# Reordering the first layers of a two-layer attention and feed-forward kernel

### What does this kernel compute?

```python
x = x + L0_xattn(layernorm(x), ctx)    # softmax(q k^T) with q, k from ctx; mixes the rows of layernorm(x)
x = x + L0_ffn(layernorm(x))           # ternary weight: scale = mean|W|, clip(round(W / scale), -1, 1), bias
x = x + L1_xattn(layernorm(x), ctx, mask, Wq, Wk, Wv, Wo)   # 16 heads, 8 key heads
x = x + L1_ffn(layernorm(x))           # silu(gate) * up, 2 of 4 kept, down
```

### What does the change do?

Steps change places in three lists. The sum of magnitudes becomes a step of its own (W0_ABS) ahead of the matmul that adds it over partitions (W0_SUM). The context is split by halves of one 128-row block each (KC = 2), and a projection waits for each half. The flags of the ternary weight are made by VectorE and no longer by GpSimd. The normalisation of the first attention's probabilities multiplies by two columns (the reciprocal and a column of ones). In the first pair the pieces of the second batch's x are split in the first layers. The projection weights are loaded by ScalarE's queue; masks and x load earlier.

```diff
 def opening_order():
-        ("CTS", 0), ("CTS", 1), *k0, *k1, e0[0], e0[1], e0[2], r0[0], e0[3], r0[1], ("XS", 0, 0, 2), e1[0], r0[2],
-        e1[1], r0[3], ("XS", 0, 1, 0), ("ST", 0, 0), ("ST", 0, 1), e1[2], ("ST", 0, 2), ("ST", 0, 3), e1[3], r1[0], r1[1],
-        ("XS", 1, 0, 1), r1[2], r1[3], ("XS", 1, 1, 2),
+        ("CTS", 0), ("CTS", 1), ("XS", 0, 0, 2), *k0, *k1, e0[0], e0[1], ("XS", 0, 1, 0), e0[2], r0[0], e0[3], r0[1],
+        ("ST", 0, 0), r0[2], e1[0], r0[3], ("ST", 0, 1), e1[1], ("ST", 0, 2), e1[2], ("ST", 0, 3), r1[0], e1[3],
+        *r1[1:],
 def crossing_order():
-        ("CTS", 0), ("CTS", 1), ("HALVES", 1), *dn[0], ("XS", 0, 0, 2), ("XS", 0, 1, 0), *k0, *k1,
-        dn[1][0], e0[0], e0[1], dn[1][1], r0[0], e0[2], r0[1], e0[3], ("XS", 1, 0, 1), dn[1][2], r0[2], e1[0], r0[3], e1[1],
-        ("XS", 1, 1, 2), dn[1][3], ("ST", 0, 0), e1[2], ("ST", 0, 1), e1[3], ("ST", 0, 2), ("ST", 0, 3),
-        *r1,
+        ("CTS", 0), ("CTS", 1), ("HALVES", 1), *dn[0], *k0, ("XS", 0, 0, 2), *k1, ("XS", 0, 1, 0),
+        dn[1][0], *e0, dn[1][1], r0[0], e1[0], r0[1], e1[1], r0[2], e1[2], r0[3], e1[3], ("MASK",), ("XS", 1, 0, 1), dn[1][2],
+        ("ST", 0, 0), ("ST", 0, 1), r1[0], r1[1], ("XS", 1, 1, 2), dn[1][3], ("ST", 0, 2), ("ST", 0, 3), r1[2], r1[3],
 def first_layers_order(first):
-    ternary = [("W0_SUM",), *tiles("TERNARY", n=KD)] if first else []
+    if first:
+        opening = [("W0_ABS",), ("XS", 1, 0, 1), ("XS", 1, 1, 2), ("MASK",), *st[1]]
+        summed, ternary, before, behind = [("W0_SUM",)], tiles("TERNARY", n=KD), [("XP", 1)], []
+    else:
+        opening, summed, ternary, before, behind = [], [], [], [], [*st[1], ("XP", 1)]
-        *at[0], ("XP", 0), xm[0][0], st[0][0], xm[0][1], at[1][0], at[1][1], st[0][1], xm[0][2], at[1][2], at[1][3], st[0][2],
-        ("MASK",), xm[0][3], st[0][3], *st[1], ("LN", 0), ("XP", 1), xm[1][0], *ternary[0:1], ("BIAS", 0), st[1][0],
-        xm[1][1], *ternary[1:], st[1][1], xm[1][2], ("WK",), ("WV",), st[1][2], xt[0][0], xt[0][1], xm[1][3], st[1][3],
+        *at[0], ("XP", 0), *opening, xm[0][0], st[0][0], xm[0][1], *summed, at[1][0], at[1][1], st[0][1], xm[0][2], *ternary[0:1],
+        at[1][2], at[1][3], st[0][2], *ternary[1:2], *before, xm[0][3], st[0][3], ("LN", 0), *behind, xm[1][0],
+        ("WK",), ("WV",), *ternary[2:3], st[1][0], xm[1][1], *ternary[3:4], ("BIAS", 0), st[1][1], xm[1][2], st[1][2], xt[0][0], xt[0][1], xm[1][3], st[1][3],
...
     # SyncE, first pair
-                    sp.dma_start(wqk0_raw, wqk0_in).then_inc(setup_landed, 16)
-                    sp.dma_start(small[:, 6:8], bqk0_in).then_inc(setup_landed, 16)
                     load_ctx(pair, 0)
+                    sp.dma_start(small[:, 6:8], bqk0_in).then_inc(bqk_landed, 16)
                     load_ctx(pair, 1)
                     load_xt(pair, 0, 0, 2)
                     load_x(pair, 0)
-                    sp.wait_ge(ctx_split, 1)
+                    load_mask(pair)
+                    sp.wait_ge(ctx_split, KC)
                     load_xt(pair, 0, 1, 0)
-                    sp.wait_ge(ctx_split, 2)
+                    load_x(pair, 1)
+                    sp.wait_ge(ctx_split, 2 * KC)
                     load_xt(pair, 1, 0, 1)
                     sp.wait_ge(piece_split, 1)
                     load_xt(pair, 1, 1, 2)
-                    load_x(pair, 1)
...
     # GpSimd
-                        pool.tensor_scalar(w0_flag[:, i, :], w0_raw[:, i, :], ncut, None, ALU.is_lt).then_inc(flagged, 1)
...
-                            pool.tensor_scalar(prob[:, u, i, :], prob[:, u, i, :], srec[:, u, i:i + 1], None, ALU.mult)\
-                                .then_inc(norm_done, 1)
+                            pool.tensor_scalar(prob[:, u, i, :], prob[:, u, i, :], srec[:, u, i:i + 1],
+                                               ones[:, 0:1], ALU.mult, ALU.mult).then_inc(norm_done, 1)
...
     # ScalarE
-            act.wait_ge(setup_landed, 32)
+            act.dma_start(wqk0_raw, wqk0_in).then_inc(setup_landed, 16)
+            act.wait_ge(setup_landed, 16)
...
+                    elif op == "CTS":
+                        slot = f"piece{CTX_SLOT[e[1]]}"
+                        act.wait_ge(piece_landed[CTX_SLOT[e[1]]], cnt.value(slot, at[slot] + 16))
+                        for c in range(KC):
+                            nc.scalar.activation(ctx_t[0][:, e[1], c], ctx_raw[e[1]][:, c], ACT.Copy).then_inc(hi_done, 1)
...
     # VectorE
                         if pair == 0:
-                            dst, src = split_halves(e)
-                            low(dst, src, at["hi"], ctx_split)
+                            for c in range(KC):
+                                low(part(ctx_t, e[1], c), ctx_raw[e[1]][:, c], at["hi"] + c, ctx_split)
...
-                        dve.wait_ge(flagged, cnt.value("flag", at["flag"] + 1))
+                        V.tensor_scalar(w0_flag[:, i, :], w0_raw[:, i, :], ncut, None, ALU.is_lt).then_inc(dve_step, 1)
+                        dve.wait_ge(dve_step, cnt.value("step", at["step"] + 1))
```

More of the change, by code:

```diff
@@ L183 @@
     "MASK": {"step": 2}, "LN": {"xn": NT}, "XP": {"xp": NT}, "BIAS": {"biased": 1},
-    "W0_SUM": {"total": 1, "t": 1, "step": 2}, "TERNARY": {"flag": 1, "tern": 1},
+    "W0_ABS": {"total": 1}, "W0_SUM": {"t": 1, "step": 2}, "TERNARY": {"step": 1, "tern": 1},
     "WK": {"hi": 1, "w": 1, "qkv": 16}, "WV": {"hi": 1, "w": 1}, "WQ": {"hi": 1, "w": 1},
@@ L206, in moves @@
     if e[0] == "CTS":
-        return {"hi": 1, "cs": 1, f"piece{CTX_SLOT[e[1]]}": 16}
+        return {"hi": KC, "cs": KC, f"piece{CTX_SLOT[e[1]]}": 16}
     if e[0] == "XS":
@@ L373, in build @@
         stored = [sem("stored0"), sem("stored1")]
-        setup_landed, w0_landed, bias_landed = sem("setup_landed"), sem("w0_landed"), sem("bias_landed")
+        setup_landed, bqk_landed = sem("setup_landed"), sem("bqk_landed")
+        w0_landed, bias_landed = sem("w0_landed"), sem("bias_landed")
         setup_hi, setup_done, ident_done, dve_step = sem("setup_hi"), sem("setup_done"), sem("ident_done"), sem("dve_step")
-        total_done, flagged, ternary_done, bias_done = sem("total_done"), sem("flagged"), sem("ternary_done"), sem("bias_done")
+        total_done, ternary_done, bias_done = sem("total_done"), sem("ternary_done"), sem("bias_done")
         def run(eng, cnt, steps):
@@ L393, in run @@
                 steps(mlp_order(False, True, pair < PAIRS - 1), pair)
-        SPLITS = ("WK", "WV", "WQ", "WO", "WP", "XS", "CTS")
+        SPLITS = ("WK", "WV", "WQ", "WO", "WP", "XS")
         def split_halves(e):
@@ L408, in split_halves @@
                 return part(wo, e[1]), raw_o[:, e[1]]
-            if op == "CTS":
-                return part(ctx_t, e[1]), ctx_raw[e[1]]
             if op == "XS":
@@ L442, in load_x, with load_mask @@
                 sp.dma_start(x[:, b], x_rows[:, 2 * pair + b]).then_inc(x_landed[b], 16)
+            def load_mask(pair):
+                for b in range(2):
+                    sp.dma_start(mask_u8[:, b, :], mask_in[2 * pair + b:2 * pair + b + 1, :].to_broadcast([P, S]))\
+                        .then_inc(mask_landed, 16)
             def store_x(pair, b, half):
@@ L487, in _ @@
                     load_xt(pair, 0, 0, 2)
-                    sp.wait_ge(ctx_split, 2 * pair + 1)
+                    load_mask(pair)
+                    sp.wait_ge(ctx_split, (2 * pair + 1) * KC)
                     load_xt(pair, 0, 1, 0)
@@ L493, in _ @@
                     load_x(pair, 0)
-                    sp.wait_ge(ctx_split, 2 * pair + 2)
+                    sp.wait_ge(ctx_split, (2 * pair + 2) * KC)
                     load_xt(pair, 1, 0, 1)
@@ L501, in _ @@
                     load_x(pair, 1)
-                for b in range(2):
-                    sp.dma_start(mask_u8[:, b, :], mask_in[2 * pair + b:2 * pair + b + 1, :].to_broadcast([P, S]))\
-                        .then_inc(mask_landed, 16)
                 sp.wait_ge(piece_split, base + 3)
@@ L548, in _ @@
                                pattern=[[-1, P]], channel_multiplier=1).then_inc(ident_done, 1)
-            cnt = Counts(pool, ("stat", "rstd", "xn", "rs", "hi", "hs", "t"))
+            cnt = Counts(pool, ("stat", "rstd", "xn", "rs", "hi", "hs"))
             made = {}
@@ L564, in steps @@
                         pool.tensor_tensor(nmr[:, b], nmr[:, b], rstd[:, b], ALU.mult).then_inc(rstd_done, 1)
[L565 to L568, removed]
-                        pool.tensor_scalar(w0_flag[:, i, :], w0_raw[:, i, :], ncut, None, ALU.is_lt).then_inc(flagged, 1)
-                    elif op == "W0_SUM":
-                        made["cuts"] = at["t"]
                     elif op == "BIAS":
@@ L590, in steps @@
                                                any_valid[:, b:b + 1], ALU.mult, ALU.mult).then_inc(norm_done, 1)
-                    elif op in SPLITS and not (op == "CTS" and pair == 0):
+                    elif op == "CTS":
+                        if pair > 0:
```

(25 more changed lines are left out.)

### What does the profiler show before the change?

The page is one execution under the profiler, slowest core; times in us unless marked ns, Lnnn a source line. Parts: engine busy times, 40 slices in busy tenths (PEclk is TensorE's granted clock), DMA queues, the critical chain, the costliest instruction groups (busy, mean ns, idle before and its releaser), DMA issues.

```text
span 1643.2 us, 23620 instructions
## 1 busy us (share of the span) xinstructions
PE 1590.6 (97%) x7586; PEld 1303.4 (79%) x7586; DVE 957.7 (58%) x2035; ACT 768.3 (47%) x1484; POOL 631.7 (38%) x582
## 2 busy tenths in 40 slices
PE   6799999999999999999989999999999999999998
PEld 4577888888888788888867788888888887888886
DVE  4676666666566646434558665666666665634543
ACT  5355555555554642332255655555555554422321
POOL 5533323333332543532475333323323323633532
PEclk8899999999999999999989999999999999999999
DMA  4000100000100211201140001000001011201101
GB/s 176 26 20 33 33 0 32 32 0 32 32 13 1 77 56 35 77 33 44 39 164 2 19 33 33 31 1 32 32 0 32 13 39 52 77 26 52 64 1 52
DMA packets 18746, 63.41 MB, mean 39 GB/s; under 512 B 1920, under 2 KB 2432, under 8 KB 18560
## 3 DMA queue, kind: packets, MB, share of 16 engines
q1 hardware_dynamic: 18544, 61.61, 11.1%
q10 hardware_dynamic: 144, 1.05, 0.2%
HBM read 58.46 MB, written 4.19 MB: 38 GB/s over the span
## 4 chain that ended last, share of the span: by engine, by line
PE 85%; DVE 6%; ACT 4%; issue 2%; POOL 2%; DMA 0%; POOLq 0%; SPq 0%; ACTq 0%; DVEq 0%
PE bank L635 56%; PE bank L760 10%; PE bank L797 9%; PE bank L654 8%; PE bank L729 2%; DVE area L942 1%; ACT area L858 1%; DVE xn L1090 1%; ACT xn L878 1%; ACT area L908 1%; ACT prob L840 1%; DVE prob L1033 1%; POOL xt L594 0%; DVE x L1058 0%; POOL prob L586 0%
## 5 line engine op out<-in xcount | busy, mean ns | idle before, releaser
L635 PE MATMUL bank<-xt,area 128*128 128x512 f32 x2304 | 538.5, 390 | 1.8 <-DVE prob L1068 1.4
L635 PE MATMUL bank<-area 128*128 128x512 f32 x1968 | 530.5, 405 | 2.3 <-DVE area L942 1.4
L635 PEld LDWEIGHTS bank<-xt,area 128*128 128x128 f32 x2304 | 431.2, 188 | 92.8 <-DVE prob L1068 2.2
L635 PEld LDWEIGHTS bank<-area 128*128 128x128 f32 x1968 | 347.3, 189 | 64.8 <-DVE area L942 2.3
L589 POOL TENSOR_SCALAR prob<-prob,srec,any_valid 128x512 f32<-128x512 f32 x256 | 195.6, 769 | 505.4 <-DVE srec L1043 504.1
L942 DVE TENSOR_TENSOR area<-bank,area 128x512 fp32r<-128x512 f32 x400 | 272.2, 689 | 187.0 <-ACT area L858 178.3
L594 POOL TENSOR_TENSOR area<-raw,area 128x512 fp32r<-128x512 f32 (+2 forms) x146 | 228.0, 1581 | 170.0 <-ACT area L908 169.7
L840 ACT ACTIVATE prob<-prob,smin 128x512 f32<-128x512 f32 x256 | 185.0, 723 | 194.1 <-DVE smin L1033 194.1
L760 PE MATMUL bank<-area 128*128 128x512 f32 x768 | 219.0, 394 | 3.1 <-DVE area L942 3.1
L858 ACT ACTIVATE area<-bank 128x512 fp32r<-128x512 f32 x304 | 177.1, 588 | 95.6 <-PE bank L654 95.5
L599 POOL TENSOR_TENSOR area<-prob,area 128x512 fp32r<-128x512 f32 x64 | 110.7, 1760 | 226.5 <-ACT area L923 226.5
(11 more groups left out here) (77 smaller groups left out, 1128.0 us busy)
## 6 DMA issues: line engine op xcount, KB each, us to landing
raw<-in_L_ffn_w_gate_up SPq DMA_DIRECT2D x32, 512.0 KB, 3.3
raw<-in_L_xattn_Wqkv SPq DMA_DIRECT2D x16, 768.0 KB, 4.3
raw<-in_L_xattn_Wo SPq DMA_DIRECT2D x16, 512.0 KB, 3.3
raw<-in_L_ffn_w_down SPq DMA_DIRECT2D x16, 512.0 KB, 3.4
raw<-in_x_cols SPq DMA_DIRECT2D x8, 512.0 KB, 6.4
x<-in_x SPq DMA_DIRECT2D x4, 1024.0 KB, 5.6
out<-x SPq DMA_DIRECT2D x8, 512.0 KB, 2.8
raw<-in_ctx_cols SPq DMA_DIRECT2D x4, 512.0 KB, 3.7
```

The source lines that it names most:

```text
L635: last = nc.tensor.matmul(dst, w, m, start=(k, i) == (0, 0), stop=(k, i) == (len(pairs) - 1, 2))
```

### How fast was the old version?

| | before |
|---|---|
| median of 3 runs | 1645.18 us |
| profiled execution | 1644.99 us |
| its span | 1643.2 us |
| PE busy | 1590.6 us (97%) |
| DVE busy | 957.7 us (58%) |
| ACT busy | 768.3 us (47%) |
| POOL busy | 631.7 us (38%) |

### What did the forecast say?

TensorE, 97% busy over the span, was taken as the bound, so only its standing stretches could be won: 7 + 5 + 1.5 + 3 + 2.5 = 19 us, less 2 us, gives 17 us and 1628 us, range 1618 to 1640.

### Did it help?

The edit saved 1.1% of the run time.

The kernel after takes 1626.55 us (median of 4 runs, 1625.93 to 1628.11) against 1644.8 us before in the same runs: ratio 0.9892, 95% interval 0.988 to 0.9904, so 18.2 us faster. The span of the profiled execution goes from 1643.2 to 1626.2 us.

A forecast was written before the change was run, and what follows sets the result against it.

The forecast's parts named there:

- the start: Opening, first 100 us: the context in halves and its earlier load give about 1.5 us.
- GpSimd's probabilities: First 125 us: two-column normalisation and moved x pieces remove some 5 of TensorE's 6.5 us wait for probabilities.
- the clock: Behind the holes in the first 100 us: shorter holes win back half of the low granted clock's cost, 3 us.
- the crossing: Passage to the second pair of batches: two x copies move behind the projections, 2.5 us of TensorE's standing won.
- a later stage: Deduction from the summed gains: 2 us taken off for a later stage that finds its inputs no earlier.
- The late sum: First 125 us: moving the ternary weight's sum of magnitudes ahead wins back 7 of TensorE's 9.7 us wait.
- strongest way to the other side: Both pairs: ScalarE's x-piece wait and VectorE's flags and mask ahead of evictions put holes back, 1650 us; slower: chance 0.05.

### Why was the prediction right, and where its terms were wrong?

The forecast was 1628 us (1618 to 1640); measured were 1626.55 us. That it came so close is in part luck. Its sum was 6.5 us in the opening (1.5 us for the start, 5 us for GpSimd's probabilities), 10 us in the first layers (7 us for the sum of magnitudes, 3 us for the clock), 2.5 us at the crossing to the second pair, less 2 us for a later stage: 17 us. By the traces the opening gave 3.7 us, the first layers 13.6 us, the crossing nothing, and nothing was lost later. Too much in two places was made up by too little in the others.

**The main cause.** Some 13.6 of the 17 us that the traces differ by lie between the first attention's products and the first feed-forward. There, three things of the kernel before came only behind the first batch's normalisation, which ended at 57.5 us: the second batch's shift and then the sum of magnitudes, both on ScalarE, and the flags of the ternary weight on GpSimd, behind a bias addition of 5 us. Each engine works through its list in order, so that TensorE waited for whichever came last. With the new order of these layers alone (and what it needs: the flags on VectorE, masks and x loaded earlier) the kernel before took 1634.06 us, 11.4 us less (ratio 0.9935, 0.9919 to 0.9952), and the first feed-forward started 11.8 us earlier.

**The late sum, 7 of 9.7 us: the step that failed.** The prediction took the length of a wait for the price of its cause. With the sum alone moved ahead the kernel before took 1645.89 us (ratio 1.0006, 0.9997 to 1.0016): TensorE waited 11.3 us at later transposes, since VectorE stood at the ternary weight until the flags on GpSimd, behind the bias, ended at 68.8 us, hardly before the 69.3 us of the kernel before. With the ternary steps moved ahead too it took 1640.34 us; with the sum ahead, the ternary steps left in place and their flags given to VectorE it took 1642.81 us. Taking things back from the kernel after costs much: with the sum and the ternary steps back in their places it took 1637.26 us, with the mask, the second batch's statistics and its shift back 1634.56 us. These two cost 10.7 and 8.0 us, together more than the 13.6 us of the whole stretch, and the sum alone gains nothing: the chains run side by side, and most of the gain comes only when all of them have moved. The forecast's 7 us and the 3 us for the clock stood for what was 10.9 us of waiting and 2.6 us of clock; the 2 us taken off for a later stage were not lost.

**The clock, 3 us: right in size, not in place.** The forecast took half of two stretches of low clock. Behind the hole at the sum 24 matmuls took 8.22 us; without it 48 took 11.17 us, 2.6 us less for 24, and the granted clock from 60 to 70 us went from 0.62 to 1.00. The other stretch gave nothing: the first 24 matmuls of the first attention's products took 7.36 us before and 7.68 us after.

**GpSimd's probabilities, 5 us: right in kind, a little large.** The wait went from 6.5 to 2.4 us, of which 2.8 us at the first batch, in the opening, and 1.2 us at the second, which is in the 13.6 us above. With the multiplication by one column put back the first transposes started 3.1 us later, and the kernel took 1632.16 us. The wait at the first batch was then 5.64 us, no less than the 5.26 us before, though the x pieces of the second batch were out of the way: there the second column did it.

**The start, 1.5 us: 1.15 us by the traces** (first projection at 8.36, then 7.21 us); no run puts its edits back alone. The prediction's strongest way to the other side, that ScalarE would wait for an x piece ahead of the first projection's eviction, did not come about: in the kernel after the copy of the piece ended at 9.71 us, and ScalarE then stood 0.51 us until TensorE had made the projection. Nor did the flags and the mask on VectorE open a new hole: between the first attention's products and the first feed-forward TensorE waited 0.74 us in all.

**The crossing, 2.5 us: nothing.** The gain is 17.27 us at the first pair's feed-forward and 17.0 us at the end. TensorE's waits at the crossing were 4.32 + 2.92 + 1.61 us before, 8.85 us, and 5.55 + 0.83 + 1.06 + 0.70 + 0.67 us after, 8.81 us. The two x copies, 2.0 us, did leave ScalarE's way: from the last kept row to TensorE's next projection it was 4.06 us before and is 3.15 us now. But VectorE's comparing and choosing of the kept rows, on which the projections' evictions wait, grew from 13.1 us (809.57 to 822.69 us) to 15.3 us, and the first wait is 1.2 us longer than before. No run puts the crossing's order back alone; this is read from the traces. VectorE's timeline of the kernel after:

```profile
803.20 0.41 DVE L1118 TENSOR_TENSOR xn<-xn 128x512 bf16<-128x512 bf16 x1
803.54 0.68 DVE L1128 SCALAR_TENSOR_TENSOR prob<-xn,prob 128x512 f32<-128x512 bf16 x1
804.14 1.52 DVE L1121 TENSOR_TENSOR xn<-xn 128x512 bf16<-128x512 bf16 x1
805.58 2.35 DVE L1128 SCALAR_TENSOR_TENSOR prob<-xn,prob 128x512 f32<-128x512 bf16 x2
```

GpSimd's timeline of the kernel after, the split of the kept rows beside them:

```profile
803.75 3.03 POOL L600 TENSOR_TENSOR area<-prob,area 128x512 fp32r<-128x512 f32 x2 [2.02 <-ACT area L931]
```

The same two choices in VectorE's timeline of the kernel before:

```profile
821.41 1.28 DVE L1118 SCALAR_TENSOR_TENSOR prob<-xn,prob 128x512 f32<-128x512 bf16 x2
```

GpSimd's timeline of the kernel before:

```profile
820.68 6.83 POOL L599 TENSOR_TENSOR area<-prob,area 128x512 fp32r<-128x512 f32 x4 [2.36 <-ACT area L923]
```

A comparison of 0.41 us takes 1.52 us, and two choices that took 1.28 us before take 2.35 us, 2.2 us in all, while GpSimd subtracts beside them. In the kernel before GpSimd was the slower one: its four subtractions took 6.83 us, against 5.53 us in the kernel after. With the context split in one piece at the crossing the kernel took 1627.14 us, with 15.26 us of comparing and choosing, so it is not the number of GpSimd's context instructions. What tips the order was not settled; a shift of some tenths of a microsecond between the engines may do, and no run isolates it.

### What carries over to other kernels?

When an engine in order shows one long wait, look up when the next things that it needs are ready before pricing the wait: here 9.7 us of wait taken away came back as 11.3 us at later transposes. Moving work ahead pays in full only when all that comes behind the same event moves together, so take the lists of all engines between two fixed instructions and ask of each step what it truly depends on. Compare two traces at instructions that both have; the differences there say in which stage the time went, where shares of busy time and totals of waits do not.

### What did the hardware show unexpectedly?

VectorE's instructions on two SBUF inputs, or from SBUF to SBUF by a scalar, can lose about 1.1 us beside an instruction of GpSimd that reads SBUF: a comparison of 0.41 us became 1.52 us beside subtractions of 1.5 us, and making a flag of the ternary weight, 0.48 us, took 1.53 us beside the bias addition of 1.3 us a tile. The Trainium skill, on the page "SBUF — State Buffer", section "Who interferes with whom", says that the two engines share a pair of ports as an exclusive lock, held for a whole instruction, and that the one that issues first makes the other wait; these traces agree: the excess, 1.1 us, is under one GpSimd instruction, and in the same work at the crossing VectorE loses 2.2 us in the kernel after, while in the kernel before GpSimd takes 1.3 us more.

GpSimd multiplies a 128x512 tile by two columns in 0.76 us and by one in 1.56 us. The trace of the kernel before has both. In the kernel after four tiles of the first attention take 3.02 us; with one column put back there, and nothing else changed, they take 6.22 us: it is the form that matters and not the surroundings.
